# Layer 1's linear-attention scores summed in PSUM, and layer 3's first twelve weight steps loaded during its attention

**Profiler page.** One profiled execution on the slowest core, in us unless ns is written; L12 is line 12 of the kernel. 1 busy time (PEld: TensorE's weight loads), 2 busy tenths in 40 slices (PEclk: granted clock), 3 DMA queues, 4 the chain that ended last, 5 costly groups with the idle time before them and its releaser, 6 DMA issues. The chain is left out here.

```text
span 2448.8 us, 39869 instructions
## 1 busy us (share of the span) xinstructions
PE 1966.0 (80%) x11558; PEld 1537.9 (63%) x11560; DVE 1347.0 (55%) x4434; ACT 1254.3 (51%) x3970; POOL 727.4 (30%) x571
## 2 busy tenths in 40 slices
PE   3598899986489999999999898456799734888787
PEld 3366566654268777877878776446688622555665
DVE  2677422245468777877878223555433546777144
ACT  1488533321467777777776212157577310887221
POOL 0344000046344444434432000165000541442045
PEclk9999999988689999999999998578799965999788
DMA  7411133334100000000000110071255320000644
GB/s 273 183 57 58 44 95 93 93 103 134 67 1 1 1 1 1 1 1 1 1 1 1 45 45 30 3 301 64 80 160 159 100 83 0 30 7 2 221 153 134
DMA packets 96050, 173.40 MB, mean 71 GB/s; under 512 B 18074, under 2 KB 73695, under 8 KB 94192
## 3 DMA queue, kind: packets, MB, share of 16 engines
q1 hardware_dynamic: 77424, 126.99, 15.2%
q0 software_dynamic: 18432, 44.05, 5.8%
HBM read 112.27 MB, written 65.01 MB: 72 GB/s over the span
## 5 line engine op out<-in xcount | busy, mean ns | idle before, releaser
L1538 ACT ACTIVATE a_s<-a_s,a_nmax 128x128 f32<-128x128 f32 (+1 forms) x512 | 226.4, 445 | 41.1 <-DVE a_nmax L1595 40.6
L989 POOL DMA_INDIRECT f_yg<-y,l_slot x128 | 127.2, 994 | 375.2 <-issue 360.2
L744 DVE TENSOR_TENSOR e_hid<-e_gate,e_pG 128x128 f32<-128x128 f32 (+1 forms) x192 | 59.3, 309 | 231.6 <-ACT e_gate L695 231.6
L1595 DVE CUSTOM_DVE_ANT_0 a_s<-a_ring,all_cmask 128x128 f32<-128x128 f32 (+1 forms) x512 | 157.7, 349 | 45.5 <-PE a_ring L1454 45.5
L2272 DVE SCALAR_TENSOR_TENSOR a_s<-a_s,a_rinv,a_g 128x128 f32<-128x128 f32 (+1 forms) x256 | 168.5, 700 | 4.6
L1028 ACT ACTIVATE f_gate<-f_pg 128x512 f32<-128x512 f32 x60 | 35.9, 599 | 223.9 <-PE f_pg L907 223.9
L2253 DVE CUSTOM_DVE_ANT_0 a_s<-a_pS,all_cmask 128x128 f32<-128x128 f32 (+1 forms) x256 | 81.0, 354 | 121.6 <-PE a_pS L2054 121.6
L284 POOL DMA_INDIRECT xg<-late_xn,l_slot_d x128 | 126.5, 989 | 38.1 <-issue 38.1
L2083 PE MATMUL a_pout<-a1w_wo,a_oT 128*128 128x256 f32 x512 | 132.0, 380 | 2.6 <-ACT a_oT L2189 2.0
L1464 PE MATMUL a_ppT<-all_ident,a_s 128*128 128x128 f32 x768 | 130.5, 282 | 1.6 <-DVE a_pT L1610 0.8
L1981 POOL TENSOR_TENSOR a_src<-a_qk,a1w_cos 128x1280 f32<-128x1280 f32 x32 | 93.2, 2912 | 125.8 <-PE a_pt L2043 125.8
(11 more groups left out here) (341 smaller groups left out, 5615.3 us busy)
## 6 DMA issues: line engine op xcount, KB each, us to landing
e_xs<-xg SPq DMA_DIRECT2D x176, 128.0 KB, 2.2
y<-e_ys SPq DMA_DIRECT2D x176, 128.0 KB, 1.7
l_wres<-in_L_resident SPq DMA_DIRECT2D x3, 4224.0 KB
xg<-blank_zeros SPq DMA_DIRECT2D x4, 3072.0 KB, 20.2
s_w<-in_L_bank SPq DMA_DIRECT2D x32, 384.0 KB, 3.9
l0e_wres<-in_L_resident SPq DMA_DIRECT2D x4, 2432.0 KB
f_w<-in_L_bank SPq DMA_DIRECT2D x16, 448.0 KB, 3.3
f_w<-in_L_shared SPq DMA_DIRECT2D x14, 448.0 KB, 3.8
```

What stands on the lines that cost most here:

```text
L989: nc.gpsimd.indirect_dma_start(out=yg[i % GR][:, :], out_offset=None, in_=y, in_offset=bass.IndirectOffsetOnAxis(ap=slot[:, t, j:j + 1], a ...
L1538: last = nc.scalar.activation(s[:, r, lo_:hi_], s[:, r, lo_:hi_], ACT.Exp, scale=-1.0, bias=nmax[:, r, t:t + 1], accum_out=rsum[hb % 2][:, ...
L1595: last = nc.vector.tensor_tensor_reduce(s[:, r, lo_:hi_], ring[H % QD][:, lo_:hi_], const["cmask"][:, lo_:hi_], op0=ALU.add, scale=-scale, ...
```

**Old kernel.**

| what | value |
| --- | --- |
| time, median of 3 runs (lowest to highest) | 2456.11 us (2451.3 to 2463.12) |
| profiled execution: time, span | 2450.54 us, 2448.8 us |
| layer 1 attention, 900 to 1000 us: busy PE, DVE, ACT, POOL | 93.72, 73.97, 72.67, 38.81 us; granted clock 1.00 |
| layer 3 experts, 2250 to 2300 us: busy PE, DMA share | 34.84 us of 50, 0.47; granted clock 0.80 |
| layer 3 experts, 2300 to 2350 us: busy PE, DMA share | 34.96 us of 50, 0.62; granted clock 0.89 |
| layer 3 attention, 2150 to 2200 us: busy PE, DMA share | 45.51 us of 50, 0.03; granted clock 1.00 |

**Computes.**

```python
qs = softmax(q); ks = softmax(k); gl = log_sigmoid(k) / 16
sq = rotary(q);  sk = rotary(k)
S = S * exp(g_t)[..., None] + k_t[..., None] * v_t[..., None, :]   # per token, keys ks, gates gl
o_gla = einsum('bhk,bhkv->bhv', q_t, S)                            # queries qs
attn = softmax(where(causal, sq @ sk.T * scale, min))
o = 0.5 * (attn @ v) + 0.5 * o_gla
out = o @ Wo
```

```python
h = silu(xg @ gate_w[e].T) * (xg @ up_w[e].T);  y = h @ down_w[e].T
```

**Modification.** Layer 1: the gated scores are no longer formed in a bank of their own. After the transposes of the softmax weights into `ppT`, two matmuls with key and query swapped add the gated scores, already transposed, in the same bank; VectorE multiplies the sum with the transposed mask on its way to `pT` (`keep_p`, which replaces ScalarE's `copy_p`). The inverse sums of q are now multiplied in before the turn, by `decay_qk`, in two halves of five instructions, one slot apart. GpSimd scales the softmax weights (`weigh`) and runs by slots, its rotation spread over three of them. The freed bank makes `pt` two banks; ScalarE copies batches 0 and 4, VectorE 1, 2 and 3; the lead of the group work grows from 10 to 11 slots. VectorE adds the group's output before the inverse instead of last in its slot. Layer 3: the weights have twelve buffers instead of four, which the attention's `resident` list fills; the queue of `slot_experts` loads only steps 12 to 15, each ahead of the rows of the step eight before it.

```diff
@@ -1122,14 +1122,23 @@
 NSLOT = SEX * CAP
 
 
-def slot_experts(nc, name, const, a, bank, xg, y, y_out, rows_in):
-
-    NW, XR, YR = 4, 4, 4
-    WB = KD * 2 * P + D
+NW = 12
+WB = KD * 2 * P + D
+
+
+def slot_weights(kept, bank):
+
+    w = [[kept.sb(f"w{i}_{j}", [P, WB]) for j in range(2)] for i in range(NW)]
+    w_in = [kept.sem(f"w_in{i}") for i in range(NW)]
+    return w, w_in, [(w[q][j][:, :], bank[2 * q + j, :, 0:WB], w_in[q]) for q in range(NW) for j in range(2)]
+
+
+def slot_experts(nc, name, const, a, bank, xg, y, y_out, rows_in, w, w_in):
+
+    XR, YR = 4, 4
     S2 = 2 * CAP
     with ExitStack() as ctx:
         sp = Space(nc, ctx, name)
-        w = [[sp.sb(f"w{i}_{j}", [P, WB]) for j in range(2)] for i in range(NW)]
...
+                sync.wait_ge(*rows_in)
                 for q in range(SCH + 4):
                     if q < SCH:
-                        after(sync, y_done, q + 1 - NW)
-                        for j in range(2):
-                            sync.dma_start(w[q % NW][j][:, :], bank[2 * q + j, :, 0:WB]).then_inc(w_in[q % NW], 16)
-                        if q == 0:
-                            sync.wait_ge(*rows_in)
+                        n = q + NW - XR
+                        if NW <= n < SCH:
+                            sync.wait_ge(y_done, n + 1 - NW)
+                            for j in range(2):
+                                sync.dma_start(w[n % NW][j][:, :], bank[2 * n + j, :, 0:WB]).then_inc(w_in[n % NW], 16)
                         after(sync, x_turned, q + 1 - XR)
                         sync.dma_start(xs[q % XR][:, :], xg[q * P:(q + 1) * P, :]).then_inc(x_in[q % XR], 16)
...
-    LEAD = 10
+    LEAD = 11
...
-        pt = sp.ps("pt", [P, 512])
+        pt = [sp.ps(f"pt{i}", [P, 512]) for i in range(2)]
...
-        pG = sp.ps("pG", [P, 512])
...
+        ON_ACT, ON_DVE = (0, 4), (1, 2, 3)
+
+        def turned_read(eng, u):
+
+            n, m = divmod(u, NTT)
+            if m in ON_ACT:
+                eng.wait_ge(tt_act_read, len(ON_ACT) * n + ON_ACT.index(m) + 1)
+            else:
+                eng.wait_ge(tt_dve_read, len(ON_DVE) * n + ON_DVE.index(m) + 1)
...
-                for n in range(NG):
+                pool.wait_ge(wts["tables_in"], 16 * 4)
+
+                def rotate_halves(n):
                     pool.wait_ge(q_read, QT * (n + 1))
+                    after(pool, rotated, n)
                     nc.gpsimd.tensor_tensor(rsin[:, :, :, 0:EH // 2], qk[:, :, :, EH // 2:EH],
                                             sin[:, :, 0:EH // 2].unsqueeze(2).broadcast_to(half),
                                             ALU.mult).then_inc(pool_chain, 1)
                     nc.gpsimd.tensor_tensor(rsin[:, :, :, EH // 2:EH], qk[:, :, :, 0:EH // 2],
                                             sin[:, :, EH // 2:EH].unsqueeze(2).broadcast_to(half),
                                             ALU.mult).then_inc(pool_chain, 1)
+
+                def rotate_whole(n):
                     after(pool, tt_done, NTT * (n - 1) + 3 if n else 0)
                     nc.gpsimd.tensor_tensor(src[:, 0, :, :, :], qk[:, :, :, :],
                                             cos[:, :, :].unsqueeze(2).broadcast_to(wide), ALU.mult).then_inc(pool_chain, 1)
+
+                def rotate_sum(n):
                     pool.wait_ge(pool_chain, 3 * n + 3)
                     nc.gpsimd.tensor_tensor(src[:, 0, :, :, :], src[:, 0, :, :, :], rsin[:, :, :, :],
                                             ALU.add).then_inc(rotated, 1)
+
+                def weigh(H):
+
+                    j = H % GQ
+                    pool.wait_ge(rinv_ready, H + 1)
+                    for t, (lo, hi) in enumerate(spans):
+                        last = nc.gpsimd.tensor_tensor(s[j][:, lo:hi], s[j][:, lo:hi],
+                                                       rinv[j][:, t:t + 1].broadcast_to([P, hi - lo]), ALU.mult)
+                    last.then_inc(p_ready, 1)
+
+                for slot in SLOTS_ALL:
+                    at = [group_at(slot, phase) for phase in range(8)]
+                    if 0 <= slot + 1 < NH:
+                        weigh(slot + 1)
+                    if at[2] is not None:
+                        rotate_halves(at[2])
+                    if at[3] is not None:
+                        rotate_whole(at[3])
+                    if at[4] is not None:
+                        rotate_sum(at[4])
...
-                    if m % 2:
-                        pe.wait_ge(tt_even_read, 3 * n + (m + 1) // 2)
-                    else:
-                        after(pe, tt_even_read if m == 0 else tt_odd_read, 3 * n if m == 0 else 2 * n + m // 2)
+                    u = NTT * n + m
+                    if u > 1:
+                        turned_read(pe, u - 2)
                     for c in range(4):
                         blk = 4 * m + c
                         kind, h, t = blk // (HB * QT), blk // QT % HB, blk % QT
-                        last = nc.tensor.transpose(pt[:, c * P:(c + 1) * P], src[:, kind, t, h, :], ident[:, :])
+                        last = nc.tensor.transpose(pt[u % 2][:, c * P:(c + 1) * P], src[:, kind, t, h, :], ident[:, :])
                     last.then_inc(tt_done, 1)
 
                 def scores(H):
                     n, h = divmod(H, GQ)
-                    pe.wait_ge(tt_even_read, 3 * n + 3)
-                    pe.wait_ge(tt_odd_read, 2 * n + 2)
+                    pe.wait_ge(tt_act_read, len(ON_ACT) * (n + 1))
+                    pe.wait_ge(tt_dve_read, len(ON_DVE) * (n + 1))
                     of = tt[n % 2]
-                    for kind, bank, read, done in ((0, pS, max_ready, s_done), (1, pG, g_read, g_done)):
-                        after(pe, read, H)
-                        nc.tensor.matmul(bank[:, 0:P], of[:, kind, h, 0, :], of[:, kind, GQ, 0, :], start=True, stop=True)
-                        nc.tensor.matmul(bank[:, P:SC], of[:, kind, h, 1, :], of[:, kind, GQ, :, :],
-                                         start=True, stop=True).then_inc(done, 1)
+                    after(pe, max_ready, H)
+                    nc.tensor.matmul(pS[:, 0:P], of[:, 0, h, 0, :], of[:, 0, GQ, 0, :], start=True, stop=True)
+                    nc.tensor.matmul(pS[:, P:SC], of[:, 0, h, 1, :], of[:, 0, GQ, :, :],
+                                     start=True, stop=True).then_inc(s_done, 1)
 
                 def turn_p(H):
+
+                    n, h = divmod(H, GQ)
+                    of = tt[n % 2]
                     pe.wait_ge(p_ready, H + 1)
                     after(pe, pT_read, H)
                     for c in range(3):
-                        last = nc.tensor.transpose(ppT[:, c * P:(c + 1) * P], s[H % GQ][:, c * P:(c + 1) * P], ident[:, :])
-                    last.then_inc(pT_done, 1)
+                        nc.tensor.matmul(ppT[:, c * P:(c + 1) * P], s[H % GQ][:, c * P:(c + 1) * P], ident[:, :],
+                                         start=(c == 0), stop=False, is_transpose=True, skip_group_check=True)
+                    nc.tensor.matmul(ppT[:, 0:SEQ], of[:, 1, GQ, 0, :], of[:, 1, h, :, :], start=False, stop=False,
+                                     skip_group_check=True)
+                    nc.tensor.matmul(ppT[:, SEQ:SC], of[:, 1, GQ, 1, :], of[:, 1, h, 1, :], start=False, stop=True,
+                                     skip_group_check=True).then_inc(pT_done, 1)
...
-                        after(act, rotated, n)
+                        after(act, pool_chain, 3 * n)
...
-                def copy_p(H):
-                    act.wait_ge(pT_done, H + 1)
-                    after(act, oT_done, H - 1)
-                    nc.scalar.activation(pT[H % 2][:, :], ppT[:, 0:SC], ACT.Copy).then_inc(pT_read, 1)
...
-                    if 0 <= slot < NH:
-                        copy_p(slot)
                     for phase in range(5, 7):
                         b = batch_at(slot, phase)
                         if b is not None:
@@ -2212,8 +2251,6 @@
                         copy_turned(at[5], 0)
                     if 0 <= slot - 1 < NH:
                         copy_o(slot - 1)
-                    if at[6] is not None:
-                        copy_turned(at[6], 2)
...
-                def decay_qk(n):
+                def decay_qk(n, t):
                     b, gr = divmod(n, HKV)
                     dve.wait_ge(inv_ready, n + 1)
                     dve.wait_ge(decay_ready, QT * (b + 1))
                     after(dve, tt_done, NTT * n)
-                    for t in range(QT):
-                        nc.vector.scalar_tensor_tensor(out=src[:, 1, t, GQ, :], in0=e[:, t, GQ, :],
-                                                       scalar=inv[n % 2][:, t * HB + GQ:t * HB + GQ + 1],
-                                                       in1=down[b % 2][:, t, gr, :], op0=ALU.mult, op1=ALU.mult)
-                    nc.vector.tensor_tensor(src[:, 1, :, 0:GQ, :], e[:, :, 0:GQ, :],
```

(103 more changed lines are left out.)

**Estimate beforehand.** TensorE was taken to bound layer 1's attention, busy 93.72 of 100 us. Gains of 36 us there and 16 us in layer 3's experts, less 1 us for loads, gave 51 us: 2456 to 2405 us, 8 in 10 between 2388 and 2436 us.

**Effect.** New time over old: 0.9741, so faster.

The kernel after took 2390.51 us (median of 3 runs, 2389.73 to 2401.89) against 2456.11 us before. The ratio is 0.9741, 95% interval 0.9703 to 0.978. The profiled execution has a span of 2387.9 us against 2448.8 us, 60.9 us less.

The account below looks back on a forecast made before the run.

Parts of the forecast that it names:

- TensorE bounds layer 1's attention, and at most 48 us of waits can go: Layer 1's attention: TensorE busy 93.72 of 100 us; removing its waits for turned-batch copies and their bank saves at most 48 us.
- 12 us of new waits: Layer 1's attention: decay instructions held behind GpSimd rotations delay the next maxima, taking back 12 us.
- 36 us for layer 1: Layer 1's attention: net gain of 36 us, from at most 48 us of waits removed and 12 us taken back.
- Bank and lead as two causes of nearly one size: Layer 1's attention: in 540 us, 20.2 us of waits go with more lead, 18.9 us with a second bank.
- The relief of VectorE, counted as nothing: Layer 1: VectorE loses the gated eviction (0.74 us a head) and the join (0.75 us alone); no gain was forecast for it.
- 15 us net for layer 3: Layer 3: 16 us gained in the experts' row waits, less 1 us for loads under its attention.
- The rows wait because they queue with the weights: Layer 3's experts: TensorE waits 21.2 us for row loads queued with weights; twelve resident steps save 16 us.
- 1 or 2 us of cost for the loads under the attention: Layer 3's attention: loading 9.4 MB under it, at a DMA share of 0.03, costs at most 1 or 2 us.
- The strongest way to a slower kernel: Layer 1's heads: GpSimd and VectorE late each slot, 0.8 us a head, 102 us against 64 gained, about 2495 us; slower 0.03.

Follow-up runs that it names:

- layer 1 part alone: The change's layer 1 edits with layer 3's code as before, against the kernel before: 2413.78 us, ratio 0.9819 (0.9776 to 0.9861).

**Why the prediction was right.**

The forecast was 2405 us with a range of 2388 to 2436 us; 2390.5 us was measured, inside the range by 2.5 us and 14.5 us under the likeliest value. The main cause of the gain is the pipeline of layer 1's attention. TensorE no longer waits for the copies of turned batches (the blocks of q and k that it transposes and other engines copy out of PSUM), and that stage takes 670.3 us in place of 712.1 us, 41.8 us of the 60.9 us between the two traces. With the layer 1 part alone the kernel took 2413.8 us against 2454.1 us.

- **"TensorE bounds layer 1's attention, and at most 48 us of waits can go": right in the cause.** TensorE did the same 3680 products, and its idle time in the stage fell from 67.0 to 28.9 us. At granted clock 1.00 its busy time in 500 us rose from 463.0 to 491.4 us. The waits that went were 51.3 us: the 48 us left out 2.7 us of waits for VectorE's copies.
- **"12 us of new waits": right in size, for the wrong reason.** The 51.3 us that went and the 38.1 us less of idle time leave 13 us of new waits, net. The argument was that the decay's instructions stand behind a GpSimd rotation and delay the row maxima. They do stand (3.81 us in place of 1.13 us for four), and VectorE spent 153.5 us in 256 of them, against 102.5 us in the kernel whose group work started 10 slots ahead as before, not 11. But TensorE waited only 0.6 us for maxima and 4.2 us for decayed rows in the whole stage. The largest new wait, which nobody forecast, is for ScalarE's copy of the value product: 11.9 in place of 2.0 us. It comes with the second bank: 1.9 us in the two kernels that had the change with one bank, 11.9 us in those with two.
- **36 us for layer 1: 5.8 us too small.** Of these, 3.3 us are the larger sum of waits, less 1.2 us for the new ones; 3.7 us are busy time that TensorE saved on the same products, for which no run shows a cause.
- **Bank and lead as two causes of nearly one size (18.9 and 20.2 us of waits in 540 us, 23 and 25 us in the stage): wrong in their shares.** The lead is the number of slots by which a group's preparation runs ahead of its heads. With it alone put back to 10, the attention took 26.0 us longer. With the turned batches alone put back to one PSUM bank, it took 9.3 us longer, as the second bank turned most of what it removed into the wait for the value product. In the kernel before, one slot more of lead gave just 11.8 us, although the 25.2 us of waits went that it was meant for: the wait for VectorE's copies in the single bank rose from 2.7 to 17.0 us. A wait in a profile is not the price of its cause.
- **The relief of VectorE, counted as nothing: half right.** With both bank and lead undone, what remains of the layer 1 part (scores summed in PSUM, the weighing on GpSimd, other copies) gave 7.3 us. But the same extra slot of lead gave 25.2 us with that remainder and 11.8 us without it. The bank gave 8.5 us at lead 10 and 9.3 us at lead 11, so it is this remainder, and not the bank, that doubles the worth of the lead. In the kernel before, VectorE's joins took 216.5 in place of 179.1 us with the slot more of lead, held by GpSimd; the remainder has no joins on VectorE. Which piece of it matters was not tried, so this last step is argued. Summing the scores in PSUM also is what frees the bank.
- **15 us net for layer 3 (16 us for its experts, 1 us of cost to its attention): met in the trace, 4 to 8 us too small over all runs.** The trace gave 13.7 and 1.9 us. The whole change was 19 us (by ratios) to 23 us (by medians) faster than the layer 1 part alone. The wait for rows fell by 15.0 us, from 21.2 to 6.2 us, as forecast. The difference is TensorE's clock and the sample. The old code's stage took 79.0, 83.4 and 87.0 us in three traces, at mean granted clocks of 0.83, 0.80 and 0.75 and nearly the same waits, and the prediction had the shortest of the three before it. The new code's took 63.0 to 65.3 us in four.
- **"The rows wait because they queue with the weights": right, but early loading isn't needed to cure it.** With the row load merely issued ahead of the weights of its step, four buffers as before, the kernel took 2435.1 us against 2457.1 us, and the stage 63.1 us. In the old order each row load stood behind a wait for a weight buffer, which comes free only when the outputs of four steps earlier are done, and behind 768 KB. The twelve resident steps remove that wait by another way, at the price of eight more buffers of 768 KB each. Whether both together give more was not tried.
- **1 or 2 us of cost for the loads under the attention: not seen.** That attention took 194.8 us without them and 194.7 us with them. Over all eight traces it took 194.7 to 198.0 us with them and 194.8 to 198.1 us without.
- **The strongest way to a slower kernel, GpSimd late in every head: did not come.** TensorE waited 0.3 us in all for the weighed scores. GpSimd itself waited 178.7 us in 500 us for its input.

The 14.6 us by which the gain (65.6 us) exceeds the forecast's 51 us add up: 5.8 us in layer 1's attention, 0.6 us in layer 3's attention and experts, 3.5 us in stages that were not forecast, and 4.7 us between the medians (65.6 us apart) and the two traces (60.9 us apart). The last two, 8.2 us, come from nothing that the prediction named. The 3.5 us are 4.9 us in layer 1's feed-forward and layer 2's attention and 1.6 us in layer 2's experts and the start of layer 3, less 3.0 us elsewhere. The code of the first did not change, and it took 386.0 us against 389.8 to 391.8 us in the seven other traces. No run explains that, and it is taken as spread between executions.

**What to carry to other kernels.**

Where in-order engines pass tiles through a chain, ask of each hand-over how far ahead the producer runs. A copy asked for directly ahead of its use cost its latency in every round here, 0.79 us in the kernel before and 0.75 us with ScalarE less loaded, and a slot more of lead removed it. What such a fix is worth depends on the rest of the pipeline: 11.8 us with the old division of work between the engines, 25 to 26 us with the new. So measure a fix with the others in place, and look for the wait that takes the place of the one that goes. Before buffers are bought for early loads, look at the order of one queue: a small load that is needed first must not stand behind a large one that waits for a buffer.

**What was not expected of the hardware.**

The same products of layer 3's experts kept TensorE busy for 52.8 us in one trace and 66.0 us in another, at mean granted clocks of 0.89 and 0.75 between its two levels, 1.2 and 2.4 GHz. In the trace after, TensorE works from 2218 to 2250 us at a mean granted clock of 0.64 and from 2250 to 2284 us at 0.94. The fields are the stretch, its length, the busy us of PE, PEld, DVE, ACT and POOL (with the number of instructions), the granted clock, the DMA share and GB/s:

```profile
2218.00:2250.00 32.00, 26.76 (x127) 23.91 (x127) 3.95 (x13) 7.15 (x18) 0.00 (x0) 0.64 0.47 149
2250.00:2284.00 34.00, 32.36 (x227) 30.01 (x226) 6.11 (x21) 10.03 (x31) 0.00 (x0) 0.94 0.25 79
```

It does 127 products in the first stretch and 227 in the second. Within the first it is at the lower level for a part in which it doesn't wait at all, right behind the 3.8 us wait for the first rows:

```profile
2221.00:2236.00 15.00, 15.00 (x63) 13.77 (x64) 1.74 (x6) 4.03 (x9) 0.00 (x0) 0.50 0.27 85
```

Whether a short wait for rows brings the lower level on is not settled. In this trace the products from 2244 us on were slow again after a wait of 2.0 us that ended at 2241.8 us. In the kernel that sends for the rows first, the clock stayed full to the end of the stage although a wait of 1.0 us fell into this stretch:

```profile
2292.10:2328.00 35.90, 32.74 (x238) 29.09 (x237) 6.38 (x22) 10.92 (x33) 0.00 (x0) 1.00 0.81 269
```

The other surprise is that 9.4 MB under a busy attention cost nothing measurable (194.7 against 194.8 us).
